# Context attention by halves of heads, three half chunks weighed after every third score; norms on two engines; first-half shift parts on GpSimd

### Which function is being tuned?

```python
# _layernorm(z) = (z - mean) / sqrt(var + eps) over the 128 features
# D_MODEL 128, 16 heads of 8; x is 1 x 1024 x 128, the context 1 x 6404 x 128
x = _layernorm(x + mamba(x))
# context attention, the stage that the change is mostly about:
qh = (x @ w_q).reshape(B, L, 16, 8).transpose(0, 2, 1, 3)
k, v = split(ctx @ w_kv)                       # one head of 8, shared by all 16 query heads
p = softmax(einsum("bhid,bjd->bhij", qh, k) / sqrt(8))
x = _layernorm(x + (einsum("bhij,bjd->bhid", p, v) merged) @ w_concat)
x = _layernorm(x + experts0(x))                # 2 shared and 15 routed experts, top 3
x = _layernorm(x + self_attention(x))          # 16 heads of 8, 1024 x 1024 scores
x = _layernorm(x + context_attention1(x))      # one head of 128 over the context
return _layernorm(x + experts1(x))             # 8 experts, top 2
```

### What was edited?

In context attention the jobs of a block are ordered by half: all 51 chunks for heads 0 to 3, then all 51 for heads 4 to 7. A weighing takes one half chunk (four column groups of 128 queries in place of 256), out of six half buffers in place of three whole ones, and three half chunks are weighed after every third score, over the block's border as well. The raw-score tiles of the next block are spread evenly over the 102 jobs; half A's shift is turned at job 57 of the block before, half B's at job 6 of its own block. Its parts for half A are made by GpSimd (in self attention too, from block 3). The four held jobs ahead of the first block go in among the others. In all six norms VectorE writes four tiles and ScalarE the other four, with a shift of minus mean times rstd. The first norm and the last lose their own block of the program and are made in the block of the stage before; aggregates of early tiles are made ahead. In self attention two matmuls with the identity put the residual into PSUM ahead of the projection, and the norm reads PSUM; in the first experts TensorE's last step is done by halves, with the residual's double added by VectorE as it copies the second half.

```diff
+    def tile(self, t):
+        return self.res[t // 4][:, t % 4, :] if isinstance(self.res, tuple) else self.res[:, t, :]
+
     def stats(self, t):
-        return self.k.nc.vector.bn_stats(self.bn[:, t, :], self.res[:, t, :])
-
-    def normalize(self, dve, link, last):
+        return self.k.nc.vector.bn_stats(self.bn[:, t, :], self.tile(t))
+
+    def aggregate(self, tiles):
+        for t in tiles:
+            ins = self.k.nc.vector.bn_aggr(self.mv[:, t, :], self.bn[:, t, :])
+        return ins
+
+    def normalize(self, dve, link, last, tiles=range(NT)):
+
         k, nc = self.k, self.k.nc
         link(last)
-        for t in range(NT):
-            ins = nc.vector.bn_aggr(self.mv[:, t, :], self.bn[:, t, :])
-        link(ins)
+        link(self.aggregate(tiles))
         nc.vector.tensor_scalar(self.var[:], self.mv[:, :, 1], EPS, None, ALU.add).then_inc(k.var_ready, 1)
         dve.wait_ge(k.sd_ready, self.n + 1)
         link(nc.vector.reciprocal(self.rstd[:], self.sd[:]))
-        for t in range(NT):
-            nc.vector.tensor_scalar(k.x_tok[:, t, :], self.res[:, t, :], self.mv[:, t, 0:1], self.rstd[:, t:t + 1],
+        nc.vector.scalar_tensor_tensor(out=self.shift[:], in0=self.mv[:, NT // 2:, 0], scalar=-1.0, in1=self.rstd[:, NT // 2:],
+                                       op0=ALU.mult, op1=ALU.mult).then_inc(k.var_ready, 1)
+        for t in range(NT // 2):
+            nc.vector.tensor_scalar(k.x_tok[:, t, :], self.tile(t), self.mv[:, t, 0:1], self.rstd[:, t:t + 1],
                                     ALU.subtract, ALU.mult).then_inc(k.tile_ready, 1)
+        if self.store_to is None:
+            dve.wait_ge(k.turned_ready, 2 * self.n + 1)
+            nc.vector.tensor_copy(k.x_T[:, 0:HALF], self.turned[:, 0:HALF])
...
-        act.wait_ge(k.var_ready, self.n + 1)
+        act.wait_ge(k.var_ready, 2 * self.n + 1)
         nc.scalar.activation(self.sd[:], self.var[:], ACT.Sqrt).then_inc(k.sd_ready, 1)
+        act.wait_ge(k.var_ready, 2 * self.n + 2)
+        for t in range(NT // 2, NT):
+            i = t - NT // 2
+            nc.scalar.activation(k.x_tok[:, t, :], self.tile(t), ACT.Identity, bias=self.shift[:, i:i + 1],
+                                 scale=self.rstd[:, t:t + 1]).then_inc(k.late_tile_ready, 1)
...
-            probs = k.sb("probs", [P, 3, BLK], F32, tmp)
+            probs = k.sb("probs", [P, BUFS, HALF], F32, tmp)
...
-            TURN_AT, LAST_AT, FIRST_TURN, LOWERED_AT = 28, NCH - 1, 66, 12
+
+
+
+            TURN_A, TURN_B, FIRST_TURN, LOWERED_AT = 57, 6, 66, 24
             first = [(0, u) for u in range(FIRST_TURN + 1)] + [(0, "A")] + [(0, u) for u in range(FIRST_TURN + 1, TILES)]
 
 
-            def border(b):
-                return [(b + 1, 0)] if b + 1 < NB else [], [(b, "B")]
-
             items_at = []
-            job_at = {}
             for b in range(NB):
-                todo = list(range(1, TILES)) if b + 1 < NB else []
-                count = len(todo)
-                for c in range(NCH):
-                    now = ([], [])
-                    if todo and c < LAST_AT:
-                        for j in range(2):
-                            n = (count * (2 * c + j + 1)) // (2 * LAST_AT) - (count * (2 * c + j)) // (2 * LAST_AT)
-                            now[j].extend((b + 1, u) for u in todo[:n])
-                            del todo[:n]
-                        if c == TURN_AT:
-                            now[1].append((b + 1, "A"))
-                    if late_jobs and c in (12, 38):
-                        job_at[b * NCH + c] = late_jobs[0]
-                        now[1].append(("job", late_jobs.pop(0)))
-                    if c == NCH - 1 and b + 1 < NB:
-                        now[1].extend(border(b + 1)[0] + border(b + 1)[1])
-                    items_at.append(now)
-            order = first + border(0)[0] + border(0)[1] + [x for now in items_at for half in now for x in half]
+                now = [[] for _ in range(EXPS)]
+                if b + 1 < NB:
+                    for u in range(TILES):
+                        now[u * EXPS // TILES].append((b + 1, u))
+                    now[TURN_A].append((b + 1, "A"))
+                now[TURN_B].append((b, "B"))
+                items_at.append(now)
+            order = first + [x for now in items_at for some in now for x in some]
...
-            def weigh(pe, blk, v):
-
-                if v == 0 and blk > 0:
+            def weigh(pe, blk, e):
+
+                j, v = divmod(e, NCH)
+                if e == 0 and blk > 0:
                     pe.wait_ge(acc_used, blk)
-                pe.wait_ge(exp_done, blk * EXPS + JOBS * (v + 1))
-
+                n = blk * EXPS + e
+                pe.wait_ge(exp_done, n + 1)
                 for q in range(4):
-                    ins = nc.tensor.matmul(acc_ps[32 * q:32 * q + 32, 0:QUART], k.val_ones[:, v, :],
-                                           probs[:, v % 3, q * QUART:(q + 1) * QUART], start=(v == 0), stop=(v == NCH - 1))
+                    ins = nc.tensor.matmul(acc_ps[32 * q:32 * q + 32, j * P:(j + 1) * P], k.val_ones[:, v, :],
+                                           probs[:, n % BUFS, q * P:(q + 1) * P], start=(v == 0), stop=(v == NCH - 1))
...
-                c, j = divmod(e, JOBS)
+                j, c = divmod(e, NCH)
                 if c == 0:
                     pe.wait_ge(shift_ready["AB"[j]], blk + 1)
-                if blk < NB - 1 or e < 3:
+                if blk < NB - 1 or e < MORE_AT + 3:
                     if not (blk == 0 and e < 3):
                         pe.wait_ge(exp_done, blk * EXPS + e - 2)
-                elif e >= LAST_BANKS:
+                elif e < MORE_AT + LAST_BANKS:
+                    pe.wait_ge(shift_ready["B"], NB)
...
-                    items = items_at[blk * NCH + e // JOBS][e % JOBS]
-                    for item in items:
-                        if item[1] != "B":
-                            issue(pe, item)
-                    of = e // 6 * 3
-                    if e == 0 and blk > 0:
-                        weigh(pe, blk - 1, NCH - 1)
-                    elif blk == NB - 1:
-                        if e % 4 == 3 and e > 4:
-                            weigh(pe, blk, e // JOBS - 3)
-                            weigh(pe, blk, e // JOBS - 2)
-                    elif e % 6 == 2 and of > 0:
-                        weigh(pe, blk, of - 2)
-                        weigh(pe, blk, of - 1)
-                    elif e % 6 == 5:
-                        weigh(pe, blk, of)
+                    for item in items_at[blk][e]:
+                        issue(pe, item)
+                    some = range(e - 5, e - 2) if e % 3 == 2 and blk + e > 2 else ()
+                    for of in some:
+                        weigh(pe, blk - (of < 0), of % EXPS)
...
-                if blk == NB - 1:
-                    weigh(pe, blk, NCH - 3)
-                weigh(pe, blk, NCH - 2)
-                if blk + 1 < NB:
-                    issue(pe, (blk + 1, "B"))
...
+                for e in range(EXPS):
+                    n = blk * EXPS + e
+                    m = P if e % NCH < NCH - 1 else TAIL
+                    if n >= BUFS:
+                        act.wait_ge(pv_done, n - BUFS + 1)
+                    act.wait_ge(score_ready, n + 1)
+                    nc.scalar.activation(probs[0:m, n % BUFS, :], score_bank(blk, e)[0:m, :], ACT.Exp).then_inc(exp_done, 1)
+                    if e == 1 and blk > 0:
+                        take_acc(act, blk - 1)
...
+                if half == "A":
+                    if blk > 0:
+                        dve.wait_ge(first_parts, 3 * blk)
+                    nc.vector.tensor_reduce(neg[:, heads], partial[:, blk % 2, heads, :], AX.X, ALU.max, negate=True).then_inc(first_parts, 1)
+                    return
...
+            def part_first(pool, blk):
+
+                if blk >= 2:
+                    pool.wait_ge(shift_turned, 2 * (blk - 2) + 1)
+                part = part2[:, blk % 2, 0:4, :]
+                pool.wait_ge(first_parts, 3 * blk + 1)
+                nc.gpsimd.tensor_copy(part[:, :, 0], neg[:, 0:4]).then_inc(first_parts, 1)
+                pool.wait_ge(first_parts, 3 * blk + 2)
+                nc.gpsimd.tensor_tensor(part[:, :, 1], neg[:, 0:4], part[:, :, 0].bitcast(F32), ALU.subtract).then_inc(first_parts, 1)
...
+            def start_sums(pe, h):
+
+                if h == 0:
+                    pe.wait_ge(pool_done, ROWS_FILLED + 1)
+                    pe.wait_ge(tile_used, NB * TILES)
+                    for half in "AB":
+                        pe.wait_ge(shift_ready[half], NB)
+                nc.tensor.matmul(out_ps[:, 4 * h:4 * h + 4, :], k.ident[:], k.x_tok[:, 4 * h:4 * h + 4, :], start=True, stop=False,
+                                 skip_group_check=True)
...
-                    add_up(dve, E - 1, 1, E // 2 - 1)
-        residual_norm(k, "norm5", acc, added=True, store=store)
+                    link = k.chain(dve)
```

(101 more changed lines are left out.)

185 lines of the change are left out of this document (94 added, 91 removed).

### Where does the old version spend its time?

How to read it: one execution, slowest core, us unless ns; L and a number is a source line. 1 busy time by engine, 2 the same in 40 slices (tenths; PEclk the granted TensorE clock), 3 DMA queues, 4 the chain that set the end, 5 groups by cost and what they waited for, 6 DMA issues and landing times. The chain is left out here.

```text
span 1942.4 us, 38478 instructions
## 1 busy us (share of the span) xinstructions
PE 1879.5 (97%) x15365; PEld 981.0 (51%) x15365; DVE 1512.1 (78%) x2805; ACT 1370.5 (71%) x2483; POOL 134.6 (7%) x115
## 2 busy tenths in 40 slices
PE   5999999999999999999999999999899999999997
PEld 2556544444444444444444444444455555777755
DVE  6888999999999999999999993233599965444335
ACT  5964688888888888888888888623388964344321
POOL 2860000000000000000000000000530000000000
PEclk8999999999999999999999999999899999999999
DMA  6210000000000000000000000033121000000010
GB/s 186 88 55 1 1 2 2 2 1 2 2 1 2 2 1 2 2 2 1 2 2 2 1 2 1 21 122 113 15 43 23 2 2 1 0 1 1 17 30 30
DMA packets 28030, 38.00 MB, mean 20 GB/s; under 512 B 7248, under 2 KB 21680, under 8 KB 27599
## 3 DMA queue, kind: packets, MB, share of 16 engines
q1 hardware_dynamic: 26670, 33.48, 6.2%
q10 hardware_dynamic: 1184, 2.10, 0.3%
HBM read 29.61 MB, written 0.65 MB: 16 GB/s over the span
## 5 line engine op out<-in xcount | busy, mean ns | idle before, releaser
L1166 DVE TENSOR_REDUCE sb_max_partial<-ps_max_ps 128x1 f32<-128x512 f32 (+1 forms) x1664 | 975.3, 662 | 36.5 <-PE ps_max_ps L895 36.1
L1148 ACT ACTIVATE sb_probs<-ps_score_ps 128x512 f32<-128x512 f32 (+1 forms) x1592 | 853.3, 597 | 108.0 <-PE ps_score_ps L1065 62.0
L1065 PE MATMUL ps_score_ps<-sb_q_stack,sb_key_stack 64*128 64x512 f32 x1561 | 565.8, 445 | 4.4 <-ACT sb_probs L1148 3.5
L895 PE MATMUL ps_max_ps<-sb_key_stack,sb_q_stack 64*128 64x512 f32 (+1 forms) x1560 | 555.7, 437 | 0.0
L1038 PE MATMUL ps_acc_ps<-sb_probs,sb_val_ones 128*32 128x256 f32 x6528 | 463.5, 387 | 0.2 <-ACT sb_probs L1148 0.2
L1065 PEld LDWEIGHTS ps_score_ps<-sb_q_stack,sb_key_stack 64*128 64x128 f32 x1561 | 265.1, 183 | 313.3 <-ACT sb_probs L1148 250.4
L895 PEld LDWEIGHTS ps_max_ps<-sb_key_stack,sb_q_stack 64*128 64x128 f32 x1560 | 264.9, 183 | 9.8 <-DVE sb_max_partial L1166 7.5
L1038 PEld LDWEIGHTS ps_acc_ps<-sb_probs,sb_val_ones 128*32 128x32 f32 x6528 | 157.0, 108 | 206.0 <-issue 131.5
L1861 DVE TENSOR_REDUCE sb_s_max_partial<-ps_s_ps 128x1 f32<-128x512 f32 x256 | 159.4, 684 | 7.0 <-PE ps_s_ps L1711 6.2
L1848 ACT ACTIVATE sb_s_probs<-ps_s_ps 128x512 f32<-128x512 f32 x256 | 137.8, 597 | 20.8 <-PE ps_s_ps L1739 17.2
L2093 DVE TENSOR_SCALAR_CACHE_REDUCE sb_x_scores<-ps_x_score_ps 128x1024 f32<-128x1024 f32 (+1 forms) x56 | 62.0, 1111 | 69.4 <-PE ps_x_score_ps L2080 69.4
(11 more groups left out here) (336 smaller groups left out, 1905.6 us busy)
## 6 DMA issues: line engine op xcount, KB each, us to landing
sb_val<-c_rows SPq DMA_DIRECT2D x16, 512.0 KB, 3.7
sb_e_gate_rows<-e_gate_dram SPq DMA_DIRECT2D x15, 512.0 KB, 3.9
sb_e_w<-L_ffn_rW SPq DMA_DIRECT2D x30, 128.0 KB, 2.1
sb_e_w<-L_ffn_W_T SPq DMA_DIRECT2D x24, 128.0 KB, 2.1
sb_ctx_T<-ctx_T SPq DMA_DIRECT2D x1, 1664.0 KB, 9.5
sb_ctx_T<-ctx_T ACTq DMA_DIRECT2D x1, 1538.0 KB, 10.1
sb_key_stack<-sb_key_halves SPq DMA_DIRECT2D x24, 64.0 KB, 2.2
sb_s_key_stack<-sb_s_highs SPq DMA_DIRECT2D x28, 32.0 KB
```

The costliest lines, as they stand in the source:

```text
L895: nc.tensor.matmul(bank((blk, u))[:, 0:n], queries, keys, start=True, stop=True).then_inc(tile_ready, 1)
L1065: nc.tensor.matmul(score_bank(blk, e), keys, queries, start=True, stop=True).then_inc(score_ready, 1)
L1148: nc.scalar.activation(probs[0:n, c % 3, j * HALF:(j + 1) * HALF], score_bank(blk, e)[0:n, :], ACT.Exp).then_inc(exp_done, 1)
L1166: nc.vector.tensor_reduce(partial[:, blk % 2, h, r:r + 1], bank((blk, u))[:, 0:RANGES[r][1]], AX.X, ALU.max).then_inc(tile_used, 1)
```

### How fast was the old version?

| what | value |
|---|---|
| median of three runs | 1945.36 us |
| the profiled execution, its own time | 1944.15 us |
| its span in the profile | 1942.4 us |
| TensorE busy (matmul) | 1879.5 us, 97% |
| TensorE busy (weight loads) | 981.0 us, 51% |
| VectorE busy | 1512.1 us, 78% |
| ScalarE busy | 1370.5 us, 71% |
| GpSimd busy | 134.6 us, 7% |
| raw-score maxima of context attention (VectorE) | 975.3 us, 1664 tiles |
| exponentials of context attention (ScalarE) | 853.3 us |
| score / raw-score / weighing matmuls of context attention | 565.8 / 555.7 / 463.5 us |
| granted clock, mean | 0.985 |

### Faster or slower?

Run time went down by 1.7%.

The kernel after takes 1910.99 us (median of four runs, 1909.67 to 1914.05), the kernel before beside it 1944.55 us (1943.60 to 1945.39): a ratio of 0.9829, 95% interval 0.9813 to 0.9845, 33.6 us less. The profiled execution after took 1914.05 us, the longest of its four, with a span of 1912.3 us, so the two profiles differ by 30.1 us only.

A forecast was written before the change was run, and what follows sets the result against it. Context attention sets the time, with VectorE and TensorE almost equally loaded. Blocks 28 us, start and last border 2, norms about 7 sum to 37 us; less 5 for new waits leaves 1913 us, range 1898 to 1932.

The forecast's parts named there:

- the main term: Context attention: a block should need some 62 us, 1.9 us less than 63.9; fifteen blocks give 28 us.
- The step that the rhythm inside a block stays as it is: Inside a context attention block: six scores with weighing take 3.59 us, so a group of one and a half chunks about 1.80.
- The step that the 2.9 us of a block outside the rhythm fall to 0.8 us: Context attention, block borders and shift turns: 2.9 us a block, with about 0.8 us left for the two turns.
- That VectorE and TensorE were almost equally loaded: Context attention: the two engines almost equally loaded, VectorE taking 977 maxima in 583.0 us of 600 us.
- That twice as many weighing matmuls cost nothing: Context attention: doubling the weighing matmuls should cost little; two half chunks of self attention hold TensorE 0.57 us.
- The rival, 1.95 us for a group of three scores: Context attention: 128-column weighing bound by weight loads or starts, 1.95 for 1.80 us, each block +5 us, about 1965; slower 0.05.
- The start and the last block, forecast as 2 us of gain: Context attention's start and the last block's border: should give 2 us more.
- The 7 us from the norms: Six norms: tiles shared with ScalarE, early aggregates, two dropped program blocks and halves in last steps save about 7 us.
- The 5 us taken off for waits on GpSimd and on banks: New waits on half A's shift through GpSimd and on banks: 5 us deducted from the 37 us sum.

### Why was the prediction right, and where its steps missed?

The forecast was 1913 us, between 1898 and 1932; the kernel takes 1910.99 us, 33.6 us less than before. The main cause is the block of context attention, which fell from 63.95 to 61.85 us: 29.5 us over 14 measured blocks, against some 28 us forecast for 15. It fell mostly because the weighing of the values now comes in even pieces, and it stopped where VectorE's own work, some 61.3 us a block, leaves no room. So the direction and the size were right. But the main term was put together from two steps that both missed and made up for each other, which is luck in the terms of the sum.

- **The step that the rhythm inside a block stays as it is missed.** It took 1.80 us for three scores and their weighing, from half of the 3.59 us that six took. Measured are 1.72 us, 3.45 us for six, which is 34 x 0.07 = 2.5 us of each block. This is the main cause of the outcome, and the prediction had no term for it. With the uneven weighing (two and four half chunks by turns) put back alone, a block took 64.56 us and the kernel 1949.21 us (its six scores took 3.67 us, a little more than the old 3.59 us, so this overstates what evenness gave); with that same uneven weighing and exponentials cut to 384 of 512 columns it took 61.98 us and 1914.11 us. The long weighing starved ScalarE, and ScalarE, behind, then held TensorE through the three score banks. With even weighing the weight loads of the scores waited 93.0 us of 500 for ScalarE in place of 128.5 us. (The part of the banks is read from the traces; a fourth score bank was not tried.) One more whole buffer for the exponentials in the kernel before left it at 1944.06 us, so it is the spacing of the weighing and not the number of its buffers.
- **The step that the 2.9 us of a block outside the rhythm fall to 0.8 us missed.** They are 61.85 - 34 x 1.72 = 3.4 us now. Even groups and only 0.8 us beside them would have made 59.3 us, less than VectorE needs. TensorE runs ahead of VectorE in the even groups and waits for it elsewhere: its raw-score tiles waited 8.7 us of 500 for VectorE to free a bank, 1.1 us of each block, in place of 4.0 us of 500 before; the rest of the 3.4 us was not taken apart. Still the border is worth something, as its old order alone, put back, costs 1.11 us a block and the kernel then takes 1927.47 us.
- **That VectorE and TensorE were almost equally loaded was right**, and it is what bounds the gain: VectorE's share rose from 96.8% to 99.1%. The parts of half A's shift, back on VectorE, cost 0.46 us a block, where VectorE spends 0.48 us on them. The three pieces undone one by one cost 2.71, 1.11 and 0.46 us a block, together 4.3 us against 2.1 us gained. They don't add up: when the uneven rhythm is back VectorE has idle time again, in which its other work can cost nothing, and the rhythm put back was slower than the old one.
- **That twice as many weighing matmuls cost nothing was right**: three halves take 0.79 us, two such groups 1.58 us against 1.57 us for one and two whole chunks. The rival, 1.95 us for a group of three scores, did not come: the group takes 1.72 us. Its price, about 1965 us, was also summed wrongly: 34 x 0.15 us in each of 15 blocks are 77 us more than the forecast, some 1990 us.
- **The start and the last block, forecast as 2 us of gain, came out near zero.** The stretch from the first norm to block 0's copy became 4.2 us shorter, and block 15 grew by 3.9 us, from 59.2 to 63.1 us. (The copy of a block's sums stands one exponential later now, but not that of the last block; so both numbers are a bit too small.) It weighs at every third score where it weighed at every fourth. Eight buffers left it at 63.03 us, and shorter exponentials, with uneven weighing, at 62.17 us, so buffers don't explain it and ScalarE at most 0.7 to 0.9 us of it. The traces point at TensorE: the four scores between two weighings ran as two pairs in 0.78 us, now three run as a pair and a single in 0.66 us, and the weighings hold it 33 x 0.79 = 26.1 us in place of 25 x 1.00 = 25.0 us. The old grouping of this block alone was not put back, so that stays a reading.
- **The 7 us from the norms were too many; what they gave stays open.** From the norm behind context attention to the last norm it is 695.7 us in the profile before and 695.7 us in the one after, with 33.5 and 34.1 us of it at half the TensorE clock. Five variants with the new code there took 688.0 to 694.9 us, and the kernel before with a fourth buffer 695.3 us, but the clock differs with them: 688.0 and 688.3 us with 17.1 us at half clock, 690.8 with 23.9, 690.2 with 27.3 and 694.9 with 32.9, against 29.2 us at half clock in the 695.3 us of the old code. At like clocks the new code is between 0 and some 5 us faster. The norm behind context attention itself comes 0.6 us sooner after the last block's copy. In self attention the two matmuls that put the residual into PSUM ahead (two records and 1.02 us each) lengthen the last block by 1.7 us and save 1.4 us behind it.
- **The 5 us taken off for waits on GpSimd and on banks were not needed there**: no turn of half A's shift was held up. In the sum they stood in for what block 15 lost and for what the norms did not give: outside the 14 blocks the forecast had some 4 us net, and the medians leave 33.6 - 29.5 = 4.1 us.

### What carries over to other kernels?

Where one engine feeds two others through a few banks, work that it does in between, like the weighing here, should come in pieces of equal size at equal distances: the same 1.58 us of weighing in pieces of 1.01 and 0.57 us, in place of 0.79 us each, cost 2.7 us in each 62 us block. Before such a change ask which engine becomes the bound next; here VectorE's own work, 99.1% of 61.85 us or some 61.3 us a block, was only 2.7 us away, and a gain larger than that was not to be had from spacing. Two errors of a sum can hide each other, so compare the terms, not the total.

### What was not expected of the hardware?

The stages behind context attention take several us more or less in kernels with the same instructions there, and most of that goes with the granted clock. In six profiles with the new code, those with 17.1, 17.1 and 23.9 us of these stages at half clock (1.2 in place of 2.4 GHz) took 688.3, 688.0 and 690.8 us, and those with 34.1, 32.9 and 27.3 us at half clock 695.7, 694.9 and 690.2 us. Most of the stretches at half clock lie shortly behind a norm or at the start of a stage, where TensorE had stood still at times: in the kernel after, the clock fell at 1217.6 us for 6.8 us, and in the 14.6 us before TensorE was busy 11.3 us. Differences of 2 us in a short stage of one profile are within that: the first experts took 130.0 to 133.3 us and self attention 220.0 to 226.9 us in the five variants, so the 1.8 and 2.1 us that these two seem to have lost are no finding.
